# The mixing stage of a windowed-attention, Nyström and experts block, written anew with one beat per tile

## What was changed

Mixing is written without a loop: `beats` lists a beat per tile, from -6 to 169, and every engine does in beat i what is due then; side work of an image is due at a fixed lag from its first tile. The queries are read from `lnT` and the copy `lt` is gone. Scores are four matmuls of 32 channels each, for two heads, into four banks, with one buffer. The turned tile has one buffer. Sums are taken with channels on partitions: four matmuls give the values and four with a block of ones (`same`) the totals, each with 32 output channels; DVE takes the reciprocal of a whole 128 x 128 tile, and the product is `onT` already. The output matmul also adds the residual (through `ident`) and `bout` in two fp16 parts; ACT copies the row to `t2`, which is stored as the residual. Normalization is on ACT, twice per tile, to fp16 and fp32. The fp16 parts are turned, and the gate uses them (`gw16`). Ranks come from differences compared with `tie`. The routed and the shared bias are added in the experts' phase. Cut to its core (the leading 20 spaces are left out):

```diff
+scores_at = psum[:, 2 * 512:6 * 512].rearrange("q (j c) -> q j c", j=4)[:, :, 0:P]
+turned_at = bank(0)
+out_at = bank(1)[:, 0:P]
+value_at = bank(6)[:, 0:P]
+total_at = bank(6)[:, P:2 * P]
...
+def beats(body):
+for i in range(-6, LAST + 42):
+def due(i, lag):
+b, off = divmod(i - lag, NP)
+return b if off == 0 and 0 <= b < NB else None
...
+    def load(b):
+        if b < NB:
+            tile(sp, w_ps, NP * (b - 1) - 1)
+            sp.dma_start(t_in[:, b % 2], mid[b].rearrange("(t p) c -> p t c", p=P)).then_inc(t_land[b % 2], 16)
+    load(0)
     for dst, name in LOADS:
         sp.dma_start(dst[:], A[name]).then_inc(m_load, 16)
+    load(1)
+    for b in range(NB):
+        load(b + 2)
+        tile(sp, t2_ok, NP * b + NP - 1)
+        sp.dma_start(res[b].rearrange("(t p) c -> p t c", p=P), t2[:, b % 2]).then_inc(stored[b % 2], 16)
...
+    def beat(i):
+        b = due(i, 11)
+        if b is not None:
+            image(gp, var_ok, b)
+            gp.tensor_tensor(rstd[:, b % 2], rstd[:, b % 2], nhalf[:, 0:NP], ALU.pow).then_inc(rstd_ok, 1)
+            image(gp, rstd_ok, b)
...
+            b = due(i, 18 + 3 * u)
+            if b is not None:
+                q = slice(4 * u, 4 * u + 4)
+                image(gp, xn_ok, b, 4 * u + 4, NP)
+                image(gp, hi_ok, b, 4 * u + 4, NP)
+                gp.tensor_tensor(xt16[:, b % 4, q, 1, :], xn[:, q, :], xt16[:, b % 4, q, 0, :], ALU.subtract)\
+                    .then_inc(lo_ok, 1)
+                image(gp, lo_ok, b, u + 1, 2)
...
+                if t == 0:
+                    image(gp, idx_ok, b)
+                for k in range(2):
+                    gp.indirect_dma_start(
+                        out=xs, out_offset=bass.IndirectOffsetOnAxis(idxl[:, b % 2, k, t:t + 1], 0),
+                        in_=xt16[:, b % 4, t].rearrange("p h c -> p (h c)"), in_offset=None)\
+                        .then_inc(sent[b % 4], 16)
...
+    def beat(i):
+        for u in range(2):
+            b = due(i, -5 + 2 * u)
+            if b is not None:
+                image(ac, qT_ps, b, u + 1, 2)
+                tile(ac, s_ps, NP * (b - 1) - 1)
+                ac.activation(qT[:, b % 2, 512 * u:512 * u + 512], side, ACT.Copy).then_inc(qT_ok, 1)
+        for lag, half, ps, ok in ((22, 0, hiT_ps, xhi_ok), (24, 1, loT_ps, xlo_ok)):
+            b = due(i, lag)
+            if b is not None:
+                image(ac, ps, b)
+                tile(ac, w_ps, NP * b + NP - 1)
+                ac.activation(x16[:, b, T * half:T * half + T], side16, ACT.Copy).then_inc(ok, 1)
+        b = due(i, 26)
+        if b is not None:
+            image(ac, gate, b, 3, 14)
+            ac.activation(lg[:], lg[:], ACT.Exp).then_inc(ex_ok, 1)
+        s = i - 2
+        if real(s):
+            b, t = divmod(s, NP)
+            tile(ac, w_ps, s)
+            if t == 0 and b >= 2:
+                ac.wait_ge(stored[b % 2], 16 * (b // 2))
+            tile(ac, st_ok, s - 2 * NP)
+            ac.activation(t2[:, b % 2, t, :], out_at, ACT.Copy).then_inc(t2_ok, 1)
+        b = due(i, -5)
...
+                ac.activation(zd[q, b % 2, :, k, :], zA[q, b, :].rearrange("p (h d) -> p h d", h=4), ACT.Copy)\
+                    .then_inc(zd_in, 1)
+        for u, lag in enumerate((15, 17, 18, 20)):
+            b = due(i, lag)
+            if b is not None:
+                if u == 0:
+                    image(ac, nmr_ok, b)
+                    image(ac, lo_ok, b - 1, 2, 2)
+                    scattered(ac, b - 4)
+                for t in range(2 * u, 2 * u + 2):
+                    ac.activation(xt16[:, b % 4, t, 0, :], t2[:, b % 2, t, :], ACT.Identity,
+                                  scale=rstd[:, b % 2, t:t + 1], bias=nmr[:, b % 2, t:t + 1]).then_inc(hi_ok, 1)
+                    ac.activation(xn[:, t, :], t2[:, b % 2, t, :], ACT.Identity,
+                                  scale=rstd[:, b % 2, t:t + 1], bias=nmr[:, b % 2, t:t + 1]).then_inc(xn_ok, 1)
+        if real(i):
+            tile(ac, d_ok, i)
+            ac.activation(e1[:, i % 2], e1[:, i % 2], ACT.Exp).then_inc(e_ok, 1)
+            tile(ac, eT_ps, i)
+            tile(ac, z_ps, i - 2)
+            ac.activation(p1T[:, i % 2].rearrange("p h t -> p (h t)"), turned_at, ACT.Copy).then_inc(eT_ok, 1)
+    beats(beat)
...
+    def soft(s):
+        view = scores_at.rearrange("q j (k l) -> q j k l", k=2)
+        peak = m1[:, s % 2, :].rearrange("q (j k) -> q j k", k=2)
+        tile(ve, s_ps, s)
+        ve.tensor_reduce(peak, view, X, ALU.max).then_inc(mx_ok, 1)
+        tile(ve, eT_ps, s - 2)
+        tile(ve, mx_ok, s)
+        ve.tensor_tensor(e1[:, s % 2].rearrange("q (j k) l -> q j k l", k=2), view,
+                         peak.unsqueeze(3).to_broadcast([P, 4, 2, LM]), ALU.subtract).then_inc(d_ok, 1)
+    def normed(s):
+        tile(ve, z_ps, s)
+        ve.reciprocal(rc[:, s % 2, :], total_at).then_inc(rc_ok, 1)
+        tile(ve, w_ps, s - 2)
+        tile(ve, rc_ok, s)
+        ve.tensor_tensor(onT[:, s % 2, :], value_at, rc[:, s % 2, :], ALU.mult).then_inc(onT_ok, 1)
+    def spread(s):
...
+    def spread(s):
+        tile(ve, st_ok, s)
+        ve.bn_aggr(mv[:, s // NP % 2, s % NP, :], st[:, s % 2, :]).then_inc(mv_ok, 1)
...
+    def gaps(b):
+        gated(b, 6)
+        ve.tensor_tensor(gap[:], lg[:].unsqueeze(2).to_broadcast([P, NP, NE, NE]),
+                         lg[:].unsqueeze(3).to_broadcast([P, NP, NE, NE]), ALU.subtract).then_inc(gate, 1)
+    def ahead(b):
+        gated(b, 7)
+        ve.tensor_tensor(gap[:].rearrange("p t a b -> p t (a b)"), gap[:].rearrange("p t a b -> p t (a b)"),
+                         tie[:].rearrange("p a b -> p (a b)").unsqueeze(1).to_broadcast([P, NP, NE * NE]),
+                         ALU.is_gt).then_inc(gate, 1)
...
+    steps = ((11, variance), (12, shift), (25, logits), (26, probabilities), (27, gaps), (28, ahead), (29, ranks),
+             (29, choice), (30, positions), (31, weights), (32, places))
+    def beat(i):
+        if real(i):
+            soft(i)
+        if real(i - 1):
+            normed(i - 1)
+        if real(i - 4):
+            spread(i - 4)
+        if real(i - 3):
+            stats(i - 3)
+        for lag, step in steps:
+            b = due(i, lag)
+            if b is not None:
+                step(b)
+    beats(beat)
...
+    def scores(s):
+        b, t = divmod(s, NP)
+        image(pe, qT_ok, b, t // 4 + 1, 2)
+        image(pe, klm_ok, b, 2, 2)
+        tile(pe, d_ok, s - 1)
+        for j in range(4):
+            rows = slice(32 * j, 32 * j + 32)
+            i = pe.matmul(scores_at[:, j, :], qT[rows, b % 2, t * P:t * P + P],
+                          klm[rows, b % 2].rearrange("p k l -> p (k l)"), start=True, stop=True)
+        i.then_inc(s_ps, 1)
+    def turn(s):
+        tile(pe, e_ok, s)
+        tile(pe, eT_ok, s - 1)
+        for h in range(4):
+            i = pe.transpose(turned_at[:, h * P:h * P + P], e1[:, s % 2, 2 * h:2 * h + 2, :].rearrange("p a l -> p (a l)"),
+                             ident[:])
+        i.then_inc(eT_ps, 1)
+    def sums(s):
+        b = s // NP
+        tile(pe, eT_ok, s)
+        image(pe, zd_in, b, 2, 2)
+        tile(pe, onT_ok, s - 1)
+        for h in range(4):
+            rows = slice(32 * h, 32 * h + 32)
+            pe.matmul(value_at[rows, :], zd[:, b % 2, h].rearrange("p k d -> p (k d)"), p1T[:, s % 2, h, :],
+                      start=True, stop=True)
+        for h in range(4):
+            rows = slice(32 * h, 32 * h + 32)
+            i = pe.matmul(total_at[rows, :], same[:].rearrange("p k d -> p (k d)"), p1T[:, s % 2, h, :],
+                          start=True, stop=True)
+        i.then_inc(z_ps, 1)
+    def out(s):
+        b, t = divmod(s, NP)
+        if t == 0:
+            landed(pe, b)
+        tile(pe, t2_ok, s - 1)
+        pe.matmul(out_at, lnT[:, b, t * P:t * P + P], wvc[:], start=True, stop=False)
+        pe.matmul(out_at, ident[:], t_in[:, b % 2, t, :], start=False, stop=False)
+        pe.matmul(out_at, ones16[0:64, :], bout2[:], start=False, stop=False)
+        tile(pe, onT_ok, s)
+        pe.matmul(out_at, onT[:, s % 2, :], wout[:], start=False, stop=True).then_inc(w_ps, 1)
...
+        for t in range(NP):
+            i = pe.transpose(side16[:, t * P:t * P + P], xt16[:, b % 4, t, half, :], ident16[:])
...
+        for t in range(NP):
+            o = side[:, NE * t:NE * t + NE]
+            hi, lo = (x16[:, b, T * k + t * P:T * k + t * P + P] for k in range(2))
+            pe.matmul(o, hi, gw16[:, 0, :], start=True, stop=False, skip_group_check=True)
+            pe.matmul(o, hi, gw16[:, 1, :], start=False, stop=False, skip_group_check=True)
+            i = pe.matmul(o, lo, gw16[:, 0, :], start=False, stop=True, skip_group_check=True)
...
+    def beat(i):
+        if real(i - 1):
+            sums(i - 1)
+        for u in range(2):
+            b = due(i, -6 + 2 * u)
+            if b is not None:
+                queries(b, u)
```

(40 more changed lines are left out.)

623 lines of the change are left out of this document (192 added, 431 removed).

## The program it belongs to

```
t = t + L1_attn(ln(t));   t = t + L1_ffn(ln(t))
attn1 = softmax(q @ k_l^T)                    # 1024 x 64 per head
out   = attn1 @ (pinv(attn2) @ (attn3 @ v)) + conv(v)
out   = out @ Wout + bout
logits = t @ gate_w.T + gate_b;  probs = softmax(logits)   # 8 experts
top_v, top_i = top_k(probs, 2)
shared = sum_n gelu(t @ sw1[n].T + sb1[n]) @ sw2[n].T + sb2.sum(0)
routed = sum_e cw[:, e] * (gelu(t @ rw1[e].T + rb1[e]) @ rw2[e].T + rb2[e])
```

## The kernel as it stood

| what | value |
|---|---|
| median of the runs | 3285.14 us |
| profiled execution, span | 3453.3 us; the page gives no other time for it |
| busy over the span | PE 85%, DVE 68%, ACT 45%, POOL 38% |
| mixing, first load to last scatter | 1728 to 2572 us |
| experts | 2575 to 3453 us, PEclk 0.98 from 2650 us on |
| L1804 maxima, mean | 680 ns, x128 |
| L1806 subtraction | 692 ns, x128 |
| L1816 product with the reciprocals | 291 ns, x128 |
| L1764 exponential | 632 ns, x128 |
| L1754 copy of the turned tile | 597 ns, x128 |
| L1824 residual addition, L1827 statistics | 288 and 295 ns, x128 each |
| L1929 aggregation | 179 ns, x128 |
| L1861, L1866, L1868 on 512 elements | 676, 692, 686 ns, x16 each |
| L1853 and L1854 comparisons | 217 and 216 ns, x128 each |
| L1696 power, L1726 subtraction on POOL | 1670 and 2130 ns, x16 each |
| L2271 scaling of a routed group | 683 ns, x71 |

### Its profile

How to read it: one execution, slowest core, us unless ns; L and a number is a source line. 1 busy time by engine, 2 the same in 40 slices (tenths; PEclk the granted TensorE clock), 3 DMA queues, 4 the chain that set the end, 5 groups by cost and what they waited for, 6 DMA issues and landing times. The chain is left out here.

```text
span 3453.3 us, 96795 instructions
## 1 busy us (share of the span) xinstructions
PE 2938.2 (85%) x35815; PEld 2159.3 (63%) x35815; DVE 2361.2 (68%) x6126; ACT 1551.4 (45%) x3112; POOL 1310.6 (38%) x1616
## 2 busy tenths in 40 slices
PE   2999999997997999988887887788829999988887
PEld 1666666665774777778855665556616666655554
DVE  3587698793555888867867676667636777666666
ACT  1475576673442333320043332323306677666665
POOL 0476576673331111100025555556550000155555
PEclk9597698796997999989998777867859999999999
DMA  3011111101221000000011111111123434322222
GB/s 114 22 40 38 38 41 39 39 29 36 71 73 43 19 24 18 18 2 4 3 30 42 45 43 35 41 39 43 43 64 84 97 95 97 85 76 79 75 78 70
DMA packets 282520, 170.58 MB, mean 49 GB/s; under 512 B 94716, under 2 KB 269192, under 8 KB 281864
## 3 DMA queue, kind: packets, MB, share of 16 engines
q1 hardware_dynamic: 265736, 131.53, 13.7%
q0 software_dynamic: 16384, 33.59, 3.2%
HBM read 75.13 MB, written 71.30 MB: 42 GB/s over the span
## 5 line engine op out<-in xcount | busy, mean ns | idle before, releaser
L2303 DVE TENSOR_TENSOR e_glo<-e_g,e_ghi 128x512 f16<-128x512 f32 x540 | 373.7, 692 | 251.2 <-ACT e_ghi L2210 190.8
L2205 ACT ACTIVATE e_g<-psum,b 128x512 f32<-128x512 f32 x540 | 370.2, 688 | 291.4 <-PE psum L2359 233.2
L2189 POOL DMA_INDIRECT e_got<-ys_dram,e_idx x256 | 251.9, 984 | 615.3 <-DMA ys_dram<-e_yo 423.8
L2376 PE MATMUL psum<-w2hi,e_ghi 128*128 (+1 forms) x2160 | 401.1, 221 | 72.6 <-DVE e_glo L2303 59.7
L2378 PE MATMUL psum<-w2lo,e_ghi 128*128 (+1 forms) x2160 | 395.8, 221 | 2.9 <-issue 2.9
L2380 PE MATMUL psum<-w2hi,e_glo 128*128 (+1 forms) x2160 | 396.0, 221 | 2.3 <-issue 2.3
L2376 PEld LDWEIGHTS psum<-w2hi,e_ghi 128*128 128x128 f16 x2160 | 212.8, 99 | 207.4 <-DVE e_glo L2303 89.9
L1738 POOL DMA_INDIRECT xs_dram<-m_xt,m_idxl x256 | 269.2, 1052 | 110.5 <-issue 72.5
L485 POOL TENSOR_TENSOR pT<-pT,rpbx 128x512 f32<-128x512 f32 x128 | 162.7, 1271 | 225.2 <-ACT pT L533 225.2
L2378 PEld LDWEIGHTS psum<-w2lo,e_ghi 128*128 128x128 f16 x2160 | 213.2, 99 | 36.8 <-issue 6.1
L2210 ACT ACTIVATE e_ghi<-psum,b 128x512 f16<-128x512 f32 x334 | 228.1, 683 | 0.0
(11 more groups left out here) (329 smaller groups left out, 7663.7 us busy)
## 6 DMA issues: line engine op xcount, KB each, us to landing
...
```

The source lines that it names most:

```text
L2189: gp.indirect_dma_start(out=got[:, q % 2, k, t, :], out_offset=None, in_=ys, in_offset=bass.IndirectOffsetOnAxis(idx[:, q // 2, i:i + 1], 0))\
L2205: ac.activation(g32[:, c % 4, :], bank(c % 4), ACT.Gelu, bias=bias, scale=1.0 / WSCALE)\
L2303: ve.tensor_tensor(glo[:, c % 4, :], g32[:, c % 4, :], ghi[:, c % 4, :], ALU.subtract)\
L2376: pe.matmul(o, ghi[:, c % 4, g], w2hi[:, e, f, :], start=first and t == 0, stop=False, skip_group_check=True)
```

## A guess before measuring

No engine full: mixing waits in a ring per tile, lengthened by side work and low clock. After the change, 12 + 127 x 4.5 + 60 = 644 against 844, experts +13, scaled by 0.951: 3107 us, range 3010 to 3235.

## Timing with the edit

Change in run time: -4.0%.

The changed kernel took 3125.89 us, the median of four runs (3109.92 to 3150.93), the kernel before 3287.76 us beside it; the ratio is 0.9604, 95% interval 0.9540 to 0.9668. The forecast of 3107 us was 19 us low.

What follows compares the result with a forecast made beforehand.

Steps and rivals of the forecast that it cites:

- the ring of a tile: Mixing: each tile waits through scores, maxima, exponential, turn, copy and sums; 6.5 us a tile before the change.
- The sum: Whole kernel: mixing 12 + 127 x 4.5 + 60 = 644 against 844, experts +13, scaled to -178: 3107 us.
- A beat: Time per tile in mixing: DVE 4.1, ACT 3.7, PE 2.8, about 4.2 with staggering, plus 0.3 for half clock: 4.5 us.
- DVE, the dearer of the two: Mixing: the dearer of DVE (4.1 us) and ACT (3.7) sets each beat, averaging about 4.2 with staggered side work.
- The ring of ACT: Mixing, per tile: ACT's work 1.51, side work 1.2 and waits of 0.9 us, given as 3.7 us.
- Column groups: Sums in mixing: the eight products with 32 output channels overlap, 0.6 us a tile.
- in file: Rival: column groups of the sums do not overlap, sums 1.7 us, beat 5.2 us, 3191 us; chance 0.13.
- the slower one: Rival: sums in file at half clock, PE needs 7.8 us a beat, 3510 us; chance 0.07.
- Half clock: Rival: TensorE's clock stays at half in mixing, PE bounds at 5.6, beat 5.8 us, 3269 us; chance 0.13.
- the scatters of the last two images: Mixing's tail: 32 scatters of 1.27 us remain behind the last maxima, 41 us of the tail's 60.
- The experts: Experts' stage: shared-bias products 7, register reads 3 and two more DMAs 3 us, +13, from +7 to +30.
- experts give more back: Rival: every register read costs 0.3 us and is felt, +30 in place of +13, 3123 us; chance 0.05.

Runs made afterwards that it cites:

- second profile: The kernel before, unchanged, profiled once more: span 3308.7 us, median 3316.41 us, first to last maxima 707.1 us.
- fifth: Changed kernel with the reciprocal taken of only 8 of the 128 columns: first to last maxima 16 us shorter.
- ninth: Changed kernel with one tile's normalizations in every beat, between exponential and its evacuation on ACT: first to last maxima 467.3 us, 13 shorter.
- eleventh: Changed kernel with both the 8-column reciprocal and one tile's normalizations in every beat: first to last maxima 432.5 us, 48 shorter.
- seventh kernel: Changed kernel with each score product contracting over all 128 rows instead of 32: first to last maxima 482.6 us against 481.3 and 479.1.
- run 33: Not a run or kernel: part of the phrase that scatters run 33 beats and more behind the first tile of their image.

## Review

### Why the prediction was right

The time was right because the ring of a tile did get shorter and the products in groups of 32 do overlap, at the sizes forecast. That it was right to 19 us is luck: three terms missed by 36 to 90 us, and partly cancel.

*The sum.* Mixing -200 forecast, -200.5 measured, but not by the forecast's numbers. The beat is 3.79 us, not 4.5: 90 us more of gain. The tail is 95.5 us, not 60: 36 less. The base, like for like (without the 12 us ahead of the first maxima), was 777 us in the second profile, not 832: 55 less, where scaling by 0.951 took off 9. Experts +29, not +13.

*A beat.* The step that failed is the sum for DVE, 4.1 us with 0.1 for staggering and 0.3 for the clock. Its durations were right: the tile's own instructions make 3.04 us (0.68 + 0.69 + 0.95 + 0.29 + 0.26 + 0.17) where 3.08 was forecast, and the side work 91 us or 0.72 a tile, for 0.8. But they were laid end to end, and they overlap by 0.43 us a tile (54 us in all), so that DVE is busy for 3.3 us; 0.47 us of idle time a tile, for 0.2, make the beat. And the 0.3 for stretches at half clock is not there: the granted clock is 0.97. "DVE, the dearer of the two" was right in kind, and wrong as a single bound: fifth, ninth and eleventh kernels show two queues at the bound, one 88% busy and one 66%. The ring of ACT, priced at 3.7 by its waits, was the nearer number, though its terms (1.51, 1.2 and 0.9) add up to 3.6.

*The reciprocal* came at 954 ns for 0.94, by the slope of the rows. The estimate of 1.2 us, from the eight repeats in the Trainium skill (VectorE: DVE Perf Modes, the walkthrough of the 8-slice pipeline), is refuted. *Column groups* overlap (0.64 us for 0.6), and *row groups* too (0.50 us for 0.35); the rival "in file" and the slower one fall with that.

*PE* is busy for 3.2 us a tile, not 2.8, which was not felt, as the seventh kernel shows. The output products take 1.12 us (1908.90 to 1910.02) for 0.88, and the change between whole-array work and groups, which stood in the sum with nothing, has a price. The last record of line 1959 begins at 1906.74 and the first of the sums, with 32 channels, 0.205 us later, 120 times in the stage at full clock; a start like it without a change (line 1955 to line 1956) comes after 0.112. So this change costs up to 0.09 us; other starts behind a change of rows or channels (line 1946 to the scores, line 1956 to the fp16 product over 64 rows) come after 0.20 and 0.207 at the least. A tile has five such changes, about 0.5 us. The rest of the 0.42 us between line 1959 and the sums is the distance of that product's own two records, 0.213, and there is no change between them.

*Half clock* fell with 0.97.

*Normalizations* were put at 0.31 us and last 0.48, or 0.385 from start to start (two per tile, so some 20 us more of ACT in 256 of them). The step put them near the duration of a plain copy (0.28), though they take a scale and a bias from memory. The Trainium skill (ScalarE: Activation LUTs, What ACT_TABLE_LOAD costs) gives 186 ns, 0.833 ns per element and 93 ns for each of the two per-partition operands, by which I estimate 479 ns; the trace has 481 and 483. No table load stands in the stage, as taken.

*The tail.* The step "the scatters of the last two images" is wrong. Scatters run 33 beats and more behind the first tile of their image, so when the tiles end more than four images are open: POOL has 74 instructions in the tail, five of them arithmetic, and the other 69 are scatters 1.26 us apart, 87 us. I counted images by the stage's side work and not by the lag in the change.

*The experts.* The 32 products measured 0.24 us each in the shared part (347.7 to 355.3 us), 7.6 for 7. The register read was priced at 3 us in all and costs 16, each read 0.23 us and every one felt: PE is 97% busy there, the reads stand between its two neighbours on DVE, and the rival "experts give more back" named this with 0.05 of the chance. Its 30 us was the true size, though with 0.3 us for a read that takes 0.23. The start of the stage, 5.6 us for 3, is the rest.
